# Dummy turns on TensorE and a new order of VectorE's and GpSimd's setup in a fused cross-attention and mixture-of-experts kernel

## What was changed

TensorE gets runs of transposes of the identity, whose results nobody reads: 14 before the first keys, 6 before the weight product, 4 before the value-bias product and 12 before the second scores. The weight product waits for its own operands alone, and VectorE no longer waits for ScalarE's copy there. On VectorE, the normalization of batch 1 moves behind the first row maximum, and the split of the last shared bias behind the second. GpSimd fills `blank` later, behind the value bias of batch 1, and the transfer of it into the sorted buffer is issued behind a load of keys.

```diff
--- before.py
+++ after.py
@@ -248,7 +248,7 @@
         cpv_in = [sem("cpv_in0"), sem("cpv_in1")]
         sw_in, w_in = sem("sw_in"), sem("w_in")
         consts = sem("consts")
-        setT, setT_out = sem("setT"), sem("setT_out")
+        setT, setT_out, wqT_out = sem("setT"), sem("setT_out"), sem("wqT_out")
         setM, setM_out = sem("setM"), sem("setM_out")
         w_hi, w_split = sem("w_hi"), sem("w_split")
         pool_chain, dve_chain = sem("pool_chain"), sem("dve_chain")
@@ -352,13 +352,14 @@
             load_weights(0)
             load_weights(1)
 
-            sp.wait_ge(zero_out, 1)
-            nc.sync.dma_start(xs_d[E * R:E * R + E * P, :].rearrange("(j p) d -> p j d", p=P), blank[:, E:ZT, :]).then_inc(zero_in, 16)
-
             for b in range(B):
                 if b + 2 < B:
                     sp.wait_ge(cT_full, 2 * (b + 1))
                     load_keys(craw[b % 2], b + 2, ctx_in[b % 2])
+                if b == 0:
+                    sp.wait_ge(zero_out, 1)
+                    nc.sync.dma_start(xs_d[E * R:E * R + E * P, :].rearrange("(j p) d -> p j d", p=P),
+                                      blank[:, E:ZT, :]).then_inc(zero_in, 16)
                 if b > 0 and b + 1 < B:
                     sp.wait_ge(pv_done, 2 * b)
                     load_keys(cpv[(b + 1) % 2], b + 1, cpv_in[(b + 1) % 2])
@@ -482,8 +483,6 @@
             for f in range(G + 2):
                 gp.memset(eights[:, f:f + 1], float(8 ** f))
             gp.memset(epad[:], 0.0)
-            ch.step(gp.memset(blank[:], 0.0))
-            gp.iota(blank[:, :, DST].bitcast(U32), pattern=[[P, ZT]], base=TOPK * T, channel_multiplier=1).then_inc(zero_out, 1)
             for u in range(YB):
                 gp.memset(yr[u][:, :, :, D:ROW], 0.0)
 
@@ -503,6 +502,8 @@
             rstd_first(2, slice(4, 8))
             rstd_first(3, slice(8, NT))
             add_value_bias(1)
+            ch.step(gp.memset(blank[:], 0.0))
+            gp.iota(blank[:, :, DST].bitcast(U32), pattern=[[P, ZT]], base=TOPK * T, channel_multiplier=1).then_inc(zero_out, 1)
 
             for b in range(B):
                 if b >= 4:
@@ -587,7 +588,7 @@
             keysT(0)
             queriesT(0)
             act.wait_ge(setT, 3)
-            a.copy(wqT[:], ps[:, 0, 0:D]).then_inc(setT_out, 1)
+            a.copy(wqT[:], ps[:, 0, 0:D]).then_inc(wqT_out, 1)
             act.wait_ge(setM, 1)
             a.copy(wqk[:], ps[:, 0, 0:2 * KD + 1]).then_inc(setM_out, 1)
             act.wait_ge(bqk_out, 1)
@@ -781,19 +782,29 @@
                 mm(places_at(b), upper[1][:], both[b % 2][:], start=True, stop=False)
                 mm(places_at(b), ones[1][:], run[b % 2][:], start=False, stop=True).then_inc(pos_full, 1)
 
+            def keep_clock(n, k=6):
+
+                for _ in range(n):
+                    tr(ps[:, k, 0:P], ident[:], ident[:])
+
             pe.wait_ge(consts, 2)
+            keep_clock(14)
             keysT(0)
             pe.wait_ge(setup_in, 16 * 6)
             tr(ps[:, 0, 0:D], wq_s[:], ident[:]).then_inc(setT, 1)
             tr(ps[:, 1, 0:KD], wk_s[:], ident[0:KD, 0:KD]).then_inc(setT, 1)
             tr(ps[:, 2, 0:NCOL], rows[:], ident[0:NCOL, 0:NCOL]).then_inc(setT, 1)
             queriesT(0)
-            pe.wait_ge(setT_out, 5)
+            keep_clock(6)
+            pe.wait_ge(wqT_out, 1)
+            pe.wait_ge(setT_out, 3)
             mm(ps[:, 0, 0:2 * KD + 1], wqT[:], wk2T[:], start=True, stop=True).then_inc(setM, 1)
             mm(ps[:, 1, 0:1], wk2T[:, 0:2 * KD], cols[:, BQ:BQ + 1], start=True, stop=True).then_inc(setM, 1)
+            pe.wait_ge(setT_out, 4)
             mm(ps[:, 2, 0:1], bqrep[:], cols[:, BK:BK + 1], start=True, stop=True).then_inc(setM, 1)
             pe.wait_ge(setM_out, 1)
             queries(0)
+            keep_clock(4)
             pe.wait_ge(vrep_out, 1)
             mm(ps[:, 6, 0:D], vrep[:], ident[:], start=True, stop=True).then_inc(vB_full, 1)
             pe.wait_ge(bqk_out, 1)
@@ -819,6 +830,8 @@
                     normedT(b - 3)
                 if b < LAST:
                     keysT(b + 1)
+                if b == 0:
+                    keep_clock(12, 7)
                 scores(2 * b + 1)
                 if b >= 3:
                     pe.wait_ge(x1_out, b - 1)
@@ -979,7 +992,7 @@
             v.tensor_copy(wk2T[:, 0:2 * KD].rearrange("p (u k) -> p u k", u=2),
                           ps[:, 1, 0:KD].unsqueeze(1).broadcast_to([P, 2, KD])).then_inc(setT_out, 1)
             v.tensor_copy(cols[:], ps[:, 2, 0:NCOL]).then_inc(setT_out, 1)
-            dve.wait_ge(setT_out, 3)
+            dve.wait_ge(setT_out, 2)
             v.tensor_copy(wk2T[:, 2 * KD:2 * KD + 1], cols[:, BK:BK + 1]).then_inc(setT_out, 1)
             v.tensor_copy(bqrep[:], cols[:, BQ:BQ + 1].broadcast_to([P, P])).then_inc(setT_out, 1)
             v.memset(ps[:, 3, 0:TAILE], -3.0e38).then_inc(fill_out, 1)
@@ -1106,7 +1119,6 @@
             dve.wait_ge(x_in1, 16)
             stats1(4, 8)
             key_bias(0)
-            norm1(1)
 
             for b in range(B):
                 row_max(2 * b)
@@ -1121,14 +1133,7 @@
                     v.tensor_copy(upper[1][:], upper[0][:])
                     v.tensor_copy(ones[1][:], ones[0][:]).then_inc(iotas_r, 1)
                     v.tensor_copy(run[0][:, 0, :], runi[:])
-                    dve.wait_ge(rest_in, 16 * 6)
-                    ch.step(v.tensor_copy(sb2h[:], sb2r[:]))
-                    ch.step(v.tensor_tensor(sb2l[:], sb2r[:], sb2h[:].bitcast(F32), ALU.subtract))
-                    ch.step(v.tensor_scalar(sb2l[:], sb2l[:], ident[0:2, 1:2], None, ALU.mult))
-                    v.scalar_tensor_tensor(out=sb2hl[:], in0=sb2h[:].bitcast(F32).unsqueeze(1).broadcast_to([2, CH // P, D]),
-                                           scalar=ident[0:2, 0:1],
-                                           in1=sb2l[:].unsqueeze(1).broadcast_to([2, CH // P, D]),
-                                           op0=ALU.mult, op1=ALU.add).then_inc(sb2_out, 1)
+                    norm1(1)
                 if b >= 2:
                     x1(b - 2)
                 if b < LAST:
@@ -1139,6 +1144,14 @@
                     slots(b - 4)
                 row_max(2 * b + 1)
                 if b == 0:
+                    dve.wait_ge(rest_in, 16 * 6)
+                    ch.step(v.tensor_copy(sb2h[:], sb2r[:]))
+                    ch.step(v.tensor_tensor(sb2l[:], sb2r[:], sb2h[:].bitcast(F32), ALU.subtract))
+                    ch.step(v.tensor_scalar(sb2l[:], sb2l[:], ident[0:2, 1:2], None, ALU.mult))
+                    v.scalar_tensor_tensor(out=sb2hl[:], in0=sb2h[:].bitcast(F32).unsqueeze(1).broadcast_to([2, CH // P, D]),
+                                           scalar=ident[0:2, 0:1],
+                                           in1=sb2l[:].unsqueeze(1).broadcast_to([2, CH // P, D]),
+                                           op0=ALU.mult, op1=ALU.add).then_inc(sb2_out, 1)
                     stats1(8, NT)
                 if b >= 2:
                     stats2(b - 2)
```

## The program it belongs to

```python
def xattn(query, key, value, Wq, bq, Wk, bk, Wv, bv):        # query (8,256,128), key = value (8,1601,64)
    q = query @ Wq + bq; k = key @ Wk + bk; v = value @ Wv + bv
    attn = softmax(einsum('bqe,bke->bqk', q, k), axis=-1)
    return einsum('bqk,bke->bqe', attn, v)

def ffn(h, norm_weight, router_w, sw1, sb1, sw2, sb2, ew1, eb1, ew2, eb2):   # 8 experts, top 2, 128 -> 512 -> 128
    n = h * rsqrt(mean(h * h, -1) + 1e-8) * norm_weight
    shared = maximum(n @ sw1 + sb1, 0) @ sw2 + sb2
    scores, idx = top_k(sigmoid(n @ router_w.T), 2)
    w = scores / (sum(scores, -1) + 1e-6)
    routed = sum over the 2 experts e of idx: w[e] * (maximum(n @ ew1[e] + eb1[e], 0) @ ew2[e] + eb2[e])
    return shared + routed

x = x + xattn(layernorm(x), ctx, ctx, ...)
x = x + ffn(layernorm(x), ...)
```

## Baseline

| what | us |
|---|---|
| time, median of 3 runs | 253.89 (253.84 to 255.18) |
| time of the profiled execution | 253.94 |
| its span | 252.2 |
| TensorE busy (PE) | 219.2 (87%) |
| VectorE busy (DVE) | 164.7 (65%) |
| GpSimd busy (POOL) | 115.5 (46%) |
| first keys landed, first transposes on TensorE | 6.47 |
| first row maximum starts (L1010) | 15.68 |
| second row maximum starts | 21.64 |
| third row maximum starts | 27.48 |
| TensorE's idle time ahead of the second scores | 1.84 |
| normalization of batch 1 on VectorE (L965) | 15.00 to 15.60 |
| split of the last shared bias on VectorE (L1125 to L1128) | 18.83 to 20.44 |
| fill of `blank` on GpSimd (L485) | 8.27 to 10.12 |
| granted TensorE clock, 20 to 22 us | 0.50 |

### One profiled run, no edit

One profiled execution on the slowest core, in us unless ns is written; L12 is line 12 of the kernel. 1 busy time (PEld: TensorE's weight loads), 2 busy tenths in 40 slices (PEclk: granted clock), 3 DMA queues, 4 the chain that ended last, 5 costly groups with the idle time before them and its releaser, 6 DMA issues.

```text
span 252.2 us, 5624 instructions
## 1 busy us (share of the span) xinstructions
PE 219.2 (87%) x1604; PEld 174.5 (69%) x1604; DVE 164.7 (65%) x574; ACT 133.0 (53%) x335; POOL 115.5 (46%) x188
## 2 busy tenths in 40 slices
PE   0879799999999999988699999999999999999500
PEld 0644466666666666665567888999999999999400
DVE  1498866768987878784745673167676766766335
ACT  2216785857575757566124343367667667667100
POOL 3820740252558584828447570035444545445500
PEclk9997999999999999999689999999999999999965
DMA  5999006362404020301031122232223222321186
GB/s 162 356 298 281 6 1 194 106 196 101 130 24 153 24 87 11 99 7 40 18 102 37 41 82 67 55 83 67 65 70 85 66 74 69 78 63 34 42 272 228
DMA packets 23713, 25.06 MB, mean 99 GB/s; under 512 B 4026, under 2 KB 18187, under 8 KB 23683
## 3 DMA queue, kind: packets, MB, share of 16 engines
q1 hardware_dynamic: 20596, 18.83, 25.7%
q0 software_dynamic: 2272, 4.72, 5.7%
q10 hardware_dynamic: 814, 1.15, 1.3%
HBM read 17.84 MB, written 6.85 MB: 98 GB/s over the span
## 4 chain that ended last, share of the span: by engine, by line
PE 70%; DVE 9%; DMA 7%; SPq 3%; POOL 3%; ACT 3%; issue 3%; ACTq 0%; POOLq 0%; DVEq 0%
PE ps L915 14%; PE ps L929 14%; PE ps L750 10%; PE ps L715 10%; PE ps L733 6%; PE ps L864 3%; PE ps L683 3%; DVE mx L1010 2%; DMA eo<-expert_out_scratch 2%; DMA craw<-in_ctx_dram 2%; PE ps L903 2%; DVE pT L1021 2%; POOL sorted_scratch L463 2%; SPq L376 2%; DVE mx L1013 1%
## 5 line engine op out<-in xcount | busy, mean ns | idle before, releaser
L531 POOL DMA_INDIRECT expert_out_scratch<-ysw,xg x39 | 37.3, 957 | 50.3 <-DVE ysw L1213 50.0
L463 POOL DMA_INDIRECT sorted_scratch<-yr,sloti x32 | 31.7, 990 | 27.9 <-DVE sloti L1097 20.5
L929 PE MATMUL ps<-W,hT 128*128 x312 | 41.3, 276 | 0.2 <-issue 0.2
L915 PE MATMUL ps<-tx,w 128*128 128x128 f32 x312 | 41.2, 275 | 0.0
L1220 DVE TENSOR_SCALAR hT<-ps,bT 128x128 f32<-128x128 f32 x78 | 23.8, 347 | 25.9 <-PE ps L915 25.4
L929 PEld LDWEIGHTS ps<-W,hT 128*128 128x128 f32 x312 | 38.0, 192 | 0.4 <-issue 0.3
L915 PEld LDWEIGHTS ps<-tx,w 128*128 128x128 f32 x312 | 37.9, 192 | 0.0
L715 PE MATMUL ps<-cT,q 64*128 64x512 f32 (+2 forms) x128 | 29.2, 566 | 3.7 <-ACT probs L556 3.5
L566 ACT COPY pT<-ps 128x512 f32<-128x512 f32 (+2 forms) x48 | 23.4, 545 | 14.1 <-PE ps L733 13.9
L733 PE MATMUL ps<-ident,probs 128*128 128x128 f32 x208 | 30.3, 279 | 0.3 <-ACT pT L566 0.3
L652 ACT ACTIVATE hT<-ps,bT 128x128 f32<-128x128 f32 x78 | 24.4, 363 | 11.3 <-PE ps L915 11.3
(11 more groups left out here) (181 smaller groups left out, 354.5 us busy)
## 6 DMA issues: line engine op xcount, KB each, us to landing
W<-in_L_ffn_ew_dram SPq DMA_DIRECT2D x16, 256.0 KB, 5.4
craw<-in_ctx_dram SPq DMA_DIRECT2D x8, 384.0 KB
cpv<-in_ctx_dram SPq DMA_DIRECT2D x8, 384.0 KB
xg<-sorted_scratch SPq DMA_DIRECT2D x39, 66.0 KB, 2.0
eo<-expert_out_scratch SPq DMA_DIRECT2D x4, 256.0 KB, 4.8
eo<-expert_out_scratch ACTq DMA_DIRECT2D x4, 256.0 KB, 5.4
out_dram<-xa SPq DMA_DIRECT2D x4, 256.0 KB, 2.6
xa<-in_x_dram SPq DMA_DIRECT2D x1, 768.0 KB, 6.5
```

The lines of the kernel that those rows point to most:

```text
L463: gp.indirect_dma_start(xs_d, bass.IndirectOffsetOnAxis(sloti[b % 2][:, s, k:k + 1], 0), yr[b % YB][:, s, k, :], None).then_inc(sorted_in[ ...
L531: gp.indirect_dma_start(eo_d, bass.IndirectOffsetOnAxis(xg[t % XG][:, DST:DST + 1].bitcast(U32), 0), ysw[t % YW][:], None).then_inc(scatte ...
L915: last = mm(ps[:, 1 + 2 * (t % 2) + j // 2, (j % 2) * P:(j % 2 + 1) * P], w1[t % 3][:, j * P:(j + 1) * P], tx[t % 2][:], start=True, stop= ...
L929: last = mm(ps[:, 5 + t % 2, 0:D], hT[t % 2][:, j, :], W[:, e[-2], H + j * P:H + (j + 1) * P], start=(j == 0), stop=(j == HB - 1))
```

## A guess before measuring

Early on, one batch's chain alternates between a slow TensorE, setup copies and VectorE's row maxima. Gains of 2.3 and 1.0 us make 3.3, less 1.3 for the split leaves 2.0: 251.9 us, 250.6 to 253.4 in 8 of 10 cases.

## Measured

Run time went down by 1.2%.

| | before | changed |
|---|---|---|
| median of 12 runs beside each other | 254.00 us | 253.44 us |
| lowest and highest | 251.14, 255.60 | 249.65, 255.41 |
| ratio, 95% interval | | 0.9884 (0.9840 to 0.9928) |

The ratio leaves out slow runs, seven of the changed kernel's twelve among them (all at 253.4 us or more), so it stands for that kernel's faster runs alone. By the ratio the kernel is 1.2% faster, about 2.9 us; by the medians of all runs it is 0.56 us faster, by their means 1.15 us (252.79 and 253.94). Run once more beside the kernel before, the ratio was 0.9866 (0.9787 to 0.9946), and the medians 253.28 and 254.21 us.

A forecast was written before the change was run, and what follows sets the result against it.

The forecast's parts named there:

- Setup and first scores at the fast rate: Before the first row maximum: added transposes speed TensorE, first scores start about 1.9 us earlier, the maximum 2.3 us earlier.
- Transposes in the wait ahead of the second scores: Twelve transposes fill TensorE's 1.84 us wait; scores gain about 1.0 us more, second row maximum starts 3.3 us earlier.
- The bias split behind the second maximum gives 1.3 us back: On VectorE before the third maximum: the 1.61 us split meets only 0.33 us of slack, so 1.3 us are lost.
- The gain at the third maximum passes on to the end: After the third maximum: the remaining 2.0 us last to the end, since VectorE and then TensorE stay the chain.
- way to slower: Fill and split idle TensorE near 27 us, the clock falls (1.5 us), fill shows (1.3 us): 255.7 us; slower by over 0.5% 0.07.
- The fill on GpSimd: The 1.85 us fill delays the third normalization to about when TensorE wants it, its transfer delays later keys; nothing counted.

## Review

### Why the prediction came near the time, and where it missed

The main cause of the measured gain is TensorE's clock in the setup. In the profiled execution of the changed kernel it was up from 6.3 us, before only from 15.9 us, and the first row maximum started at 12.30 us instead of 15.68. The new order alone moved it to 15.25 only, and that kernel took 254.59 us, not less than before (253.74). Two more kernels have the changed kernel's program up to that point and took the setup's bias rows, which landed late, at nearly the same time (7.37 and 7.59 us): with an early rise of the clock the maximum started at 12.80, with a late one at 15.41. So 2.4 to 2.6 of the 3.38 us are the clock's; the rest is shared by the order and by keys that landed earlier, which no run separates. And the main cause that the median of all runs fell by only 0.56 us is the clock too: it falls again ahead of the third keys, and in the changed kernel's two profiled executions this took back 2.88 and 2.84 us.

**Setup and first scores at the fast rate: right, and undersized.** The forecast was a start of the first scores 1.9 us earlier and of the first maximum 2.3 us earlier; they measured 2.78 and 3.38 us. Up to 0.9 us of the difference is that the first keys landed earlier, 5.57 instead of 6.47 us, which no part of the forecast had. The condition was not in the forecast either: the clock is up by then only in some executions. Of the six profiled executions with the 14 added transposes, four had it up by 6.3 us, and in two it rose at 14.5 and 16.7 us. The Trainium skill ("TensorE: Matmul & The Clock Gate", section "What's actually happening") says that the ramp varies from run to run with where the kernel starts, by about half a microsecond. These executions agree that it varies and do not show with what; the late rises lie 8 to 10 us behind the early ones, and the measurement decides.

**Transposes in the wait ahead of the second scores: right.** The forecast was 1.0 us more at the second maximum and 3.3 us in all. Measured were 0.95 and 4.33 us; the scores took 1.66 us instead of 3.14. No run leaves out these twelve alone, so that they, and not the early rise before them, kept the clock up is not shown.

**The bias split behind the second maximum gives 1.3 us back: right.** VectorE is the chain from the second to the third maximum. The gain fell from 4.33 to 3.10 us there, by 1.23. With the split alone put back, the distance was 5.52 us instead of 7.07.

**The gain at the third maximum passes on to the end: this step failed, in more than half of the runs.** The split and VectorE's other work leave TensorE idle for 2.32 us ahead of the third keys; 1.6 us into that wait the clock fell to half for 6.8 us, and 2.88 of the 3.10 us were lost by the fifth maximum. The forecast named this as its way to slower, but priced the fall with 1.5 us, one group of scores, as in the kernel before, where the fall lasted 3.4 us; here the transposes of the keys, the scores and the transposes behind them all ran slow. Filling the wait with 16 transposes kept the clock up (third to fifth maximum 12.46 us instead of 15.35) and brought the median of all runs from 253.28 to 250.77 us beside each other. That the runs of the changed kernel below 253 us are those without the fall was not seen in a trace, as both of its profiled executions have it. The mean granted clock of each run bears it out: 0.953 to 0.967 in these eight, 0.940 to 0.947 in the 11 above 253 us, and 0.947 in both traces with the fall.

**The fill on GpSimd: right, no cost.** It ran from 26.29 to 28.15 us and put the third batch's normalization to 28.34. Where the clock stayed up (the first execution with the wait filled), that normalization ended at 30.16, and TensorE took its result at 30.45 without a wait, so the margin is 0.3 us. The keys of the fourth batch were issued at 31.76 instead of 17.86 and were wanted after 40 us.

The predicted 251.9 us lies between the two groups of runs, and only three of 19 runs took between 251 and 253 us. By the ratio the time would be 0.9884 x 253.89 = 250.9 us, inside the range of 250.6 to 253.4; the median of all twelve runs, 253.44, is just above it. The two misses, 1.1 us too little at the third maximum (2.0 forecast, 3.10 measured) and up to 2.9 us lost behind it, have opposite signs, so that the number came near is in part luck.

What stays open is whether the two parts do better together. By the ratios they do: alone the transposes gave 0.9972 and the order 1.0038, together 0.9884. But the last figure leaves out the longer runs. Over all runs the median was 252.11 us with the transposes alone (mean 252.40) and 253.44 and 253.28 us with both (means 252.79 and 252.68), in different sessions, so a gain of the new order over the transposes alone is not shown; what only the whole change has is runs near 249.5 us, where the transposes alone did not come below 251.07. If the order helps, one candidate is the gap behind the 14 transposes: it was 1.61 us in the profiled execution with the transposes alone, where the clock rose late, and 0.36 to 0.44 us in the five with the order changed too, of which four rose early and one, with a gap of 0.36 us, late. This rests on single executions and was not tried by itself.

### What to carry to other kernels

Dummy matmuls in TensorE's waits can pay where TensorE is on the chain and slow: compare the same instruction early and late in the trace, not the granted clock alone. Where they do not raise the clock they only cost: with the transposes alone the first maximum came 0.90 us later, 0.31 of it because the keys landed later. When work is moved on another engine, look at the wait that it opens on TensorE downstream; here a split that costs 1.55 us, moved behind a maximum, made a wait of 0.89 us one of 2.32, and the clock lost there cost more (2.88 us) than the work. And where the clock decides, one execution is not the kernel: count how many runs fall in each group before and after, and look at the mean granted clock of each run.

### What the runs showed of the hardware

- Transposes alone raised the clock: in four executions nothing but transposes had run on TensorE when it rose, by 6.3 us; the four of the first keys took 0.66 to 1.00 us (1.08 to 1.12 in the others), and the next ones ran at the fast rate. The Trainium skill ("TensorE: Matmul & The Clock Gate", section "Part 4: PE-mode transpose") says that the full rate does not engage for transpose-mode work; for these float32 transposes the measurement decides against it.
- In a wait of 2.32 us the clock fell to half, for 6.8 us, in both profiled executions that had it, and in the wait of 1.84 us ahead of the second scores of the kernel before for 3.4 us; waits of 0.83 to 0.89 us ahead of the third keys in three other kernels brought no fall.
- The profile grants 1.00 ahead of the clock's first entry in the trace even where durations say half: with the clock shown at 1.00, the first scores took 2.81 us before and 1.64 us after the change. The first entry came at 15.9 and 24.3 us in the two kernels without added transposes.
- The first keys landed at 6.47 and 6.78 us in the two executions that have the fill early, and at 5.52 to 5.61 us in the six profiled executions that have it late. The fill's own transfer is issued at 11.47 us, after all of these; no mechanism was found, and chance is not excluded.
- At the end of the attention the clock falls too, in every kernel here: between 121 and 124 us, for 6.8 us before, with the change and with either part of it alone, and for 3.4 us with the split put back or the wait filled. From the sixteenth maximum to the end it took 140.8 us before, 140.5 with the change and 139.0 us in both profiled executions with the wait filled, so these differ by almost another 2 us there, for a reason that no run tried.
